# The Q projection of the first cross-attention as three products of rounded parts, with the split on GpSimd

**Profiler page.** How to read it: one execution, slowest core, us unless ns; L and a number is a source line. 1 busy time by engine, 2 the same in 40 slices (tenths; PEclk the granted TensorE clock), 3 DMA queues, 4 the chain that set the end, 5 groups by cost and what they waited for, 6 DMA issues and landing times.

```text
span 1195.0 us, 18439 instructions
## 1 busy us (share of the span) xinstructions
PE 1083.2 (91%) x6378; PEld 662.7 (55%) x6378; DVE 751.9 (63%) x1301; ACT 675.3 (57%) x1448; POOL 455.1 (38%) x396
## 2 busy tenths in 40 slices
PE   2699999999999999999999995869999988886996
PEld 1466666666667666776766653623434334543553
DVE  4577777777777775376566532278989873773112
ACT  2477777778677775244444421227777766664230
POOL 4376667676566665123222216310121021332112
PEclk9899999999999999999999987959999989998999
DMA  4311112111112112001000000351312021210000
GB/s 125 66 42 37 36 36 48 42 37 36 37 42 48 36 36 63 1 1 46 1 1 1 1 1 0 91 138 17 89 32 59 1 49 44 66 32 1 9 9 18
DMA packets 34282, 44.02 MB, mean 37 GB/s; under 512 B 10287, under 2 KB 16751, under 8 KB 34192
## 3 DMA queue, kind: packets, MB, share of 16 engines
q1 hardware_dynamic: 33184, 39.33, 13.8%
q0 software_dynamic: 1008, 3.53, 1.0%
HBM read 18.40 MB, written 7.66 MB: 22 GB/s over the span
## 4 chain that ended last, share of the span: by engine, by line
PE 68%; issue 11%; DVE 9%; POOL 4%; ACT 3%; SPq 2%; DMA 2%; POOLq 0%; DVEq 0%; ACTq 0%
PE score_pair L791 9%; PE out_bank L809 9%; PE pt_bank L798 9%; PE score_pair L1031 6%; PE out_bank L980 5%; PE pt_bank L959 3%; DVE nmax L1415 2%; DVE arena L1485 2%; PE proj_bank L778 2%; PE score_pair L838 2%; PE proj_bank L767 2%; PE out_bank L855 2%; PE proj_bank L828 2%; PE score_pair L936 2%; PE proj_bank L772 2%
## 5 line engine op out<-in xcount | busy, mean ns | idle before, releaser
L653 POOL TENSOR_TENSOR arena<-arena,rden 128x1024 f32<-128x1024 f32 x128 | 240.7, 1894 | 168.6 <-DVE rden L1352 168.6
L1415 DVE TENSOR_REDUCE nmax<-score_pair 128x2 f32<-128x1024 f32 (+1 forms) x160 | 179.1, 1135 | 41.8 <-PE score_pair L936 23.4
L1190 ACT ACTIVATE arena<-score_pair,nmax 128x512 f32<-128x512 f32 x256 | 175.3, 698 | 1.6 <-DVE nmax L1348 0.8
L791 PE MATMUL score_pair<-k_turn,split 128*128 128x512 f32 x512 | 161.4, 427 | 15.1 <-DMA k_turn<-split 13.4
L1348 DVE TENSOR_REDUCE nmax<-score_pair 128x2 f32<-128x1024 f32 x128 | 153.2, 1218 | 14.9 <-PE score_pair L791 13.8
L798 PEld LDWEIGHTS pt_bank<-ident,arena 128*128 128x128 f32 x1024 | 117.9, 141 | 64.8 <-issue 47.3
L1263 ACT ACTIVATE arena<-pt_bank 128x512 f32<-128x512 f32 (+1 forms) x214 | 122.4, 596 | 48.7 <-PE pt_bank L959 20.3
L798 PE MATMUL pt_bank<-ident,arena 128*128 128x128 f32 x1024 | 147.3, 276 | 1.0 <-ACT pt_sb L1194 0.7
L1355 DVE COPY pt_sb<-pt_bank 128x512 f32<-128x512 f32 x128 | 88.5, 692 | 84.1 <-PE pt_bank L798 83.8
L809 PE MATMUL out_bank<-pt_sb,v_sb 128*64 128x512 f32 x512 | 124.0, 605 | 0.0
L791 PEld LDWEIGHTS score_pair<-k_turn,split 128*128 128x128 f32 x512 | 86.6, 194 | 28.3 <-issue 15.3
(11 more groups left out here) (221 smaller groups left out, 1923.2 us busy)
## 6 DMA issues: line engine op xcount, KB each, us to landing
k_turn<-split SPq DMA_DIRECT2D x128, 128.0 KB, 2.4
split<-rows_q SPq DMA_DIRECT2D x96, 64.0 KB
rows_q<-dense SPq DMA_DIRECT2D x16, 256.0 KB, 2.0
k_turn<-rows_k SPq DMA_DIRECT2D x48, 64.0 KB
rows_k<-dense SPq DMA_DIRECT2D x8, 256.0 KB, 3.5
x<-in_x SPq DMA_DIRECT2D x4, 256.0 KB, 3.6
wo_sb<-in_L_xattn_wo POOLq DMA_DIRECT2D x2, 512.0 KB, 5.7
arena<-in_L_xattn_w POOLq DMA_DIRECT2D x1, 1024.0 KB, 6.9
```

The costliest lines, as they stand in the source:

```text
L653: nc.gpsimd.tensor_tensor(pair, pair, bcast(inverse, [P, 2, S]), ALU.mult).then_inc(deep_probs, 1)
L791: last = nc.tensor.matmul(score_bank[n % 4], q_pair[h][:, a, q * P:(q + 1) * P], kk[:, a, :], start=m == 0, stop=m == 1)
L1190: nc.scalar.activation(probs_deep[:, a, n, :], score_bank[n % 4], ACT.Exp, bias=nmax[:, a, n:n + 1], accum_out=den[:, a, n:n + 1]).then_in ...
L1415: nc.vector.reduce_max(dst, src, AX.X, negate=True).then_inc(top_ready, 1)
```

**Starting point.**

- median time (2 runs, 1191.52 to 1200.72): 1196.12 us
- profiled execution: its own time / its span: 1196.85 / 1195.0 us
- PE busy: 1083.2 us, 91% of the span
- DVE, ACT, POOL busy: 751.9, 675.3, 455.1 us
- share of PE in the chain that ended last: 68%
- granted TensorE clock, 500 to 680 us: 1.00
- PE busy, 620 to 640 us: 19.97 of 20 us

**Task.**

```python
h = _layernorm(x, g2, b2)
q = (h @ wq2).reshape(B, Sq, 16, 64)          # Q projection: 128 -> 1024
k = (cond @ wk2).reshape(B, 77, 16, 64)
v = (cond @ wv2).reshape(B, 77, 16, 64)
attn = softmax(einsum('bqhd,bkhd->bhqk', q, k) * 64 ** -0.5)
x = einsum('bhqk,bkhd->bqhd', attn, v).reshape(B, Sq, 1024) @ wo2 + bo2 + x
```

**Change tried.** The Q projection's single float32 product becomes three products of operands in the rounded type `F32R`: high weights by high input, high by low, low by high, added up in the same bank. For each batch ScalarE rounds the input (`HH`) and GpSimd subtracts to get the low part (`HL`). For each step GpSimd rounds 128 columns of the weights and subtracts (`WP`), into two buffers that alternate; in the list this stands for step s+2 behind `SUM` of step s, so in GpSimd's program behind `S` of step s. The tiles used for the parts are those of the self-attention.

```diff
 def wide_order():
-    out = [("KV", 0, 0), ("QP", 0, 0), ("BI", 2, 0), ("KV", 1, 0)]
+    out = [("HH", 2, 0), ("HL", 2, 0), ("WP", 2, 0), ("WP", 2, 1), ("KV", 0, 0), ("QP", 0, 0), ("BI", 2, 0), ("KV", 1, 0)]
     for s in range(WIDE_STEPS + 3):
+        if s in (3, 11, 19):
+            out += [("HH", 2, s // 8 + 1), ("HL", 2, s // 8 + 1)]
         for p in WIDE_STEP.split():
             if p == "{}":
+                if s + 2 < WIDE_STEPS:
+                    out.append(("WP", 2, s + 2))
...
+        w_wide = q_top[:, :, :].rearrange("p a (m x n) -> p a m x n", m=2, x=2)[:, 0, :, :, :]
+        h_wide = [split[:, 2 + i, :, :] for i in range(2)]
...
         def pool_wide(pool, kind, i, n):
+            if kind == "HL":
+                pool.wait_ge(h_wide_high, n + 1)
+                dst = h_wide[n % 2]
+                nc.gpsimd.tensor_tensor(dst[:, 1, :], hT[:, n, :], dst[:, 0, :].bitcast(F32), ALU.subtract).then_inc(h_wide_low, 1)
+            if kind == "WP":
+                if n == 0:
+                    pool.wait_ge(wide_loaded, 48)
+                    pool.wait_ge(k_deep_full, WIDE_STEPS)
+                wait(pool, q_wide_full, n - 1)
+                whole = wide_wq[:, n % 8 * P:(n % 8 + 1) * P]
+                high, low = w_wide[:, 0, n % 2, :], w_wide[:, 1, n % 2, :]
+                nc.gpsimd.tensor_copy(high, whole).then_inc(w_wide_high, 1)
+                pool.wait_ge(w_wide_high, n + 1)
+                nc.gpsimd.tensor_tensor(low, whole, high.bitcast(F32), ALU.subtract).then_inc(w_wide_low, 1)
...
             if kind == "QP":
-                pe.wait_ge(hT_ready, trn(1) + b + 1)
+                pe.wait_ge(h_wide_low, b + 1)
+                pe.wait_ge(w_wide_low, i + 1)
                 pe.wait_ge(kv_wide_ready, i + 1)
-                nc.tensor.matmul(proj_bank[:, :], wide_wq[:, cols_of], hT[:, b, :], start=True, stop=True).then_inc(q_wide_full, 1)
+                for m, (mw, mh) in enumerate(((0, 0), (0, 1), (1, 0))):
+                    last = nc.tensor.matmul(proj_bank[:, :], w_wide[:, mw, i % 2, :], h_wide[b % 2][:, mh, :], start=m == 0, stop=m == 2)
+                last.then_inc(q_wide_full, 1)
...
         def act_wide(act, kind, i, n):
+            if kind == "HH":
+                act.wait_ge(hT_ready, trn(1) + n + 1)
+                if n == 0:
+                    act.wait_ge(deep_scores, 8 * WIDE_STEPS)
+                wait(act, q_wide_full, 8 * (n - 1))
+                nc.scalar.copy(h_wide[n % 2][:, 0, :], hT[:, n, :]).then_inc(h_wide_high, 1)
```

More of the change, by code:

```diff
@@ L396, in build @@
         wide_loaded = sem("wide_loaded")
+        h_wide_high, h_wide_low = sem("h_wide_high"), sem("h_wide_low")
+        w_wide_high, w_wide_low = sem("w_wide_high"), sem("w_wide_low")
         q_wide_full, q_wide_ready = sem("q_wide_full"), sem("q_wide_ready")
```

**Outcome.** The kernel now needs 2.0% more time.

| | before | after |
|---|---|---|
| median time in the comparison | 1214.72 us (10 runs, 1191.52 to 1241.20) | 1227.84 us (11 runs, 1210.47 to 1240.00) |
| ratio after to before, with its 95% interval | | 1.0203 [1.0116, 1.0291] |
| profiled execution: its own time / its span | 1196.85 / 1195.0 us | 1210.47 / 1208.6 us |
| mean granted TensorE clock of that execution | 0.965 | 0.952 |
| PE busy | 1083.2 us | 1086.6 us |

The kernel is slower; the forecast was 1202 us. The ratio takes for each kernel only the runs within 1.5% of its own fastest one, 3 of the 10 and 7 of the 11; the medians of all runs differ by 13.1 us, 1.1%. The kernel before alone spread over 50 us, so the places are read from the traces.

The account below looks back on a forecast made before the run. TensorE was taken to set the pace in the first cross-attention. Stalls of 9 us, less 5 us returned, plus 2.4 us at the start gave about +6 us: 1202 us, 8 in 10 between 1191 and 1214.

Parts of the forecast that it names:

- TensorE is the limit in every step, so the shorter product returns 0.27 us a step: Cross-attention steps: three rounded products take 0.86 us against 1.13 for float32, 8.6 us over 32 steps if TensorE stays limiting.
- The weight split behind the normalization comes 1.1 us too late behind a bare step, and the stall repeats: GpSimd's queue in cross-attention steps: low weights ready at about 529.2, 1.1 us late; 0.8 us for each of 11, +9 us.
- The stall: TensorE's wait for low weights around bare cross-attention steps: 0.8 us for each of 11, +9 us in all.
- two terms that were both too large: Cross-attention steps: +9 us of stalls in 11 bare steps, -5 us returned by 20 steps with output projection.
- The start costs 2.4 us: a rounded copy, a subtraction, a weight split, in series: Before the first Q projection: copy 0.60 us, subtraction of 512 columns about 1.1, first weight block 0.9; some +2.4 us.
- a lower clock: TensorE's clock lowered by stalls, named with stalls passing between steps as main reasons for slower by over 2%, chance 0.20.
- The time of the kernel before is 1196 us: Whole kernel before the change: the base to which about +6 us was added to reach 1202 us.
- +6 us: Whole kernel: net sum of 9 us stalls, -5 us returned and 2.4 us at the start, about +6 us.

**Why the prediction was wrong.**

The main cause of the measured slowdown, as far as the traces show it (9.5 us in the cross-attention), is the start of the cross-attention: its first Q projection has to wait until GpSimd has split the first input and the first weight block, TensorE idles 4.46 us instead of 0.83, and within that idle time its clock falls to half, for some 10 us, 8.3 of them behind it. From the last product with V ahead of it to the third step's scores the kernel before took 16.6 us in both of its profiles, the change 22.3 and 22.7 us: some 6 us. The changed kernel with its first Q projection in plain float32 took 17.5 us there; the kernel before with nothing of the change but that wait took 23.6 us there, and 1218.46 us in all, a ratio to the kernel before of 1.0140 [1.0039, 1.0241]. The other cause, 3 us net, is GpSimd's queue in the steps.

Point by point:

- *TensorE is the limit in every step, so the shorter product returns 0.27 us a step.* This failed. In steps that also carry 16 output-projection matmuls the return was 0.16 us (6.37 to 6.21 us in most of them), as the three products took 0.97 us and not 0.86 as in the self-attention. In bare steps, without those matmuls, it was nothing: with the weight split moved out of the way, the first bare step still took 4.68 us against 4.69, and with the first projection in float32 besides, the eleven bare steps took 56.6 us against 56.0. There the next matmul waits for ScalarE's copy of the projection, which follows the maximum, the subtraction and the exponential. TensorE's idle time in that step had been almost zero in the kernel before because two equal lengths met (its matmuls ended at 526.46, the copy at 526.44), not because TensorE alone set the pace.
- *The weight split behind the normalization comes 1.1 us too late behind a bare step, and the stall repeats.* The first half was right as a mechanism: 0.97 us measured behind the first bare step. The stall did not add up as forecast, 0.8 us for each of 11 bare steps. In the change's second profile, whose clock was full over these steps, the four bare steps that follow one with output projection took 5.73 us each against 4.69, but the other seven, six of which had lasted 5.30 us or more before, together only 0.8 us more: 60.9 against 56.0 us, +4.9 us and not +9. The 18 steps with output projection behind the second product gave back 2.3 us, not 5. From the third step's scores to the last step's it took 172.7 us against 169.7, +3.0 us net. So the net size was near by luck, from two terms that were both too large. Splitting the weights ahead of the normalization took the steps from 172.7 or 173.5 to 169.6 us, with two half-clock stretches in them. The Trainium skill (GPSIMD Engine Reference, "Elementwise — side-by-side cycle accounting") lists 4497 ns for an add of 2048 float32 elements on GpSimd, an estimate of 2.2 ns each. The trace agrees: the subtraction took 1281 ns for 512 columns and 453 for 128, 2.16 ns for each one more.
- *The start costs 2.4 us: a rounded copy, a subtraction, a weight split, in series.* This is the term that was mis-sized: the start cost 5.8 and 6.1 us in the change's two profiles, and 7.0 us with the wait alone, where all products are float32. (The three parts that the forecast lists, 0.60, 1.1 and 0.9 us, add up to 2.6.) Two things were left out. GpSimd still had a reciprocal root for the next batch to do ahead of the subtraction in its queue, so that this began 1.27 us after its input was there. And the clock: the three products took 1.62 us at the start and 0.97 us in later steps, and from the first projection to the second scores 9.75 us passed instead of 7.06. The forecast had a lower clock only as a reason for being slower by over 2%, behind stalls in the steps, and not in the sum. The Trainium skill (TensorE: Matmul & The Clock Gate, "What's actually happening") says that the throttled state is the default and that activity releases it. The traces agree: the clock fell within the 4.46 us and 4.47 us of idle time in the kernels with that wait, rose again under work, and stayed at 1.00 behind idle times of 0.83 and 1.49 us in those without it.
- *The time of the kernel before is 1196 us.* In the comparison its own median was 1214.72 us, 18.6 us more, and its runs went from 1191.52 to 1241.20 us. With this the forecast of +6 us alone comes to 1220.7 us, above the end of the forecast's range, 1214 us. The spread goes with the clock in later code: between the cross-attention and layer 1's feed-forward two profiles of the unchanged kernel took 402.7 and 419.3 us, those of the change 407.6 and 412.6 us.

What stays open is the rest of the measured 2.0%, some 24 us. The cross-attention explains about 10 us of it. The medians of all runs differ by 13.1 us, the profiles don't show the change lengthening later stages, and a second comparison gave 1.1% [0.1%, 2.1%], so the 24 us may overstate the change; but whether an earlier idle stretch, or other timing of the steps, makes the long half-clock stretch where layer 1 begins likelier is not settled by one or two profiles a kernel. One sign that the timing may matter: with the weights split ahead of the normalization, five of six runs took 1237.5 to 1241.8 us, although the cross-attention itself was shorter than with the change, 207.6 against 211.0 us.

**What to carry to other kernels.**

When operands are prepared on another engine, price the first use by itself: list what already stands in that engine's queue, add the chain in series, and look whether TensorE then idles so long that the clock falls. In the loop, find the chain that closes the shortest step before crediting a shorter matmul: no idle time on TensorE doesn't show that a shorter product shortens the step. And where runs of one kernel spread over 50 us, compare the length of the stage that was changed, with its granted clock, and not the total.

**What the runs showed of the hardware.**

One unchanged program took between 1189.93 and 1257.43 us on the same chip, in step with its mean clock (0.964 and 0.901 in those two runs). Three products of rounded parts, 128x128 by 128x512, took 0.97 us at full clock where one float32 product took 1.13 us, and 1.62 against 2.04 us at half clock. The longest half-clock stretch of the traces lies where layer 1 begins, in code that is the same in all of these kernels: the granted clock between 770 and 880 us was 0.88 and 0.67 in two profiles of the kernel before, and 0.60 in the one with the weight split moved ahead. Stretches of 3.4 us at half clock also fell inside the cross-attention's steps, in four of five profiles with three products a step and in none of three with float32 products. TensorE was busy for 166.6 of the 170 us from 510 to 680 us before the change, and for 158.6 of them in the change's second profile.
